# Expert routing of two mixture-of-experts layers in two halves of the tokens, with the first half routed inside the attention loop and the second half's results added in a later loop

## The edit

The 16 tiles of a layer are routed as two halves of 8, each with its own DRAM tensors and 23 blocks (16 and up to 7 part-filled), 46 in all. The first half's norm, transposes and gate logits are spread over late steps of the attention loop (step numbers of `route_step` are those of a tile at stage 10); its choice of experts stands at step 8 and its slots at step 9, which are the loop's steps 18 and 19 of 0 to 23. After the attention loop the second half goes the same way. GpSimd scatters the first half's rows after its attention work, then four of the second half's 16 scatters, and the other twelve one by one between the result stores of the first blocks. The first half's results are loaded once block 30's work is under way and added inside the block loop. In layer 2 the second half's results are added inside the attention loop of layer 3, at the end of its step 3, with the norm of those tiles behind them. In layer 3 the first half of the output is stored ahead of the last loads. The reciprocal root of the in-loop norms is a power on GpSimd in place of Newton steps on VectorE.

```diff
-EXPERTS, BLOCKS = 8, 39
...
+EXPERTS, HALF, HBLOCKS = 8, 8, 23
+BLOCKS = 2 * HBLOCKS
...
+        expert_rows = [[dram(f"expert_rows{L}{h}", HBLOCKS * P, ROW) for h in range(2)] for L in (2, 3)]
+        expert_results = [[dram(f"expert_results{L}{h}", 2 * HALF * P + HBLOCKS * P, DIM) for h in range(2)] for L in (2, 3)]
...
-                    pool.wait_ge(roots_ready, A.L - 1)
+                    pool.wait_ge(roots_ready, 1 if A.L == 2 else 2 if i.t < HALF else 3)
...
-            tile_steps(pool, body, 2)
+                step = route_step(at)
+                if step in (1, 5):
+                    quad_roots(pool, BLOCK[A.L], step // 4)
+                if step in (1, 2, 5, 6):
+                    norm_pair(pool, BLOCK[A.L], (1, 2, 5, 6).index(step))
+            tile_steps(pool, body, ATT_DEPTH)
...
-                    combine(dve, BLOCK[2])
-                    norm_roots(dve, 0, done=(roots_ready, 2))
+                    norm_roots(dve, 0, done=(roots_ready, 2), tiles=range(HALF))
...
+                if A.L == 3 and (i := at(0)) is not None and i.t == 3:
+                    combine(dve, BLOCK[2], (2, 3))
+                    for t in range(HALF, TILES):
+                        ins = dve.bn_stats(stats[:, 0, t, :], x[:, t, :])
+                    linked_ln(dve, ins)
+                    norm_roots(dve, 0, done=(roots_ready, 3), tiles=range(HALF, TILES))
+                step = route_step(at)
+                if step in (1, 5):
+                    aggregate_quad(dve, BLOCK[A.L], step // 4)
+                if step == 8:
+                    choose_experts(dve, BLOCK[A.L], 0)
+                if step == 9:
+                    place_rows(dve, BLOCK[A.L], 0)
             tile_steps(dve, body, ATT_DEPTH)
...
+                step = route_step(at)
+                if step in (2, 3, 6, 7):
+                    copy_pair(act, BLOCK[A.L], (2, 3, 6, 7).index(step))
+                if step == 8:
+                    copy_logits(act, BLOCK[A.L], 0)
+                if step == 9:
+                    choice_weights(act, BLOCK[A.L], 0)
...
+                    if pairs_turned_until(i.t + 2 - 10):
+                        pe.wait_ge(pair_copied, BLOCK[A.L].n * 8 + pairs_turned_until(i.t + 2 - 10))
...
+                step = route_step(at)
+                if step in (2, 3, 6, 7):
+                    pe.wait_ge(v_copied, A.base + min(step + 9, TILES))
+                    turn_pair(pe, BLOCK[A.L], (2, 3, 6, 7).index(step))
+                if step == 8:
+                    pe.wait_ge(v_copied, A.base + TILES)
+                    route_logits(pe, BLOCK[A.L], 0)
+                if step == 9:
+                    rank_rows(pe, BLOCK[A.L], 0)
...
+        def aggregate_quad(dve, B, q):
+            dve.wait_ge(x_stats, 16 * B.layer + 4 * q + 4)
+            for t in range(4 * q, 4 * q + 4):
+                ins = dve.bn_aggr(moments[:, 0, t, :], stats[:, 0, t, :])
+            ins.then_inc(quad_aggregated, 1)
+        def quad_roots(pool, B, q):
+            some = slice(4 * q, 4 * q + 4)
+            pool.wait_ge(half_cleared, 1)
+            pool.wait_ge(quad_aggregated, 2 * B.n + q + 1)
+            pool.tensor_scalar(quad_var[:, :], moments[:, 0, some, 1], EPS, None, ALU.add).then_inc(quad_var_ready, 1)
+            pool.wait_ge(quad_var_ready, 2 * B.n + q + 1)
+            pool.tensor_tensor(rstd[:, 0, some], quad_var[:, :], minus_half[:, :], ALU.pow).then_inc(quad_rooted, 1)
+            pool.wait_ge(quad_rooted, 2 * B.n + q + 1)
...
+        def norm_pair(eng, B, p):
+            for t in range(2 * p, 2 * p + 2):
+                ins = eng.tensor_scalar(xn_all[:, t, :], x[:, t, :], moments[:, 0, t, 0:1], rstd[:, 0, t:t + 1],
+                                        ALU.subtract, ALU.mult)
+            ins.then_inc(pair_normed, 1)
...
+        def turn_pair(pe, B, p):
+            pe.wait_ge(pair_normed, 8 * B.n + p + 1)
+            lag = 1 if p < 5 else 2
+            if 8 * B.n + p + 1 - lag > 0:
+                pe.wait_ge(pair_copied, 8 * B.n + p + 1 - lag)
+            for j in range(2):
+                last = pe.transpose(pair_bank(p)[:, P * j:P * j + P], xn_all[:, 2 * p + j, :], ident)
+            last.then_inc(pair_turned, 1)
...
+        def route_logits(pe, B, h):
+            pe.wait_ge(pair_copied, 8 * B.n + 4 * h + 4)
+            for j in range(HALF):
+                last = pe.matmul(ps[:, 7, 384 + 16 * j:400 + 16 * j], xT[:, HALF * h + j, :], gate_w[:, B.layer - 1, :], start=True, stop=True)
+            last.then_inc(logits_done, 1)
...
+        def choose_experts(dve, B, h):
+            E, some = EXPERTS, half_tiles(h)
...
+        def rank_rows(pe, B, h):
+            wide = HALF * EXPERTS
+            pe.wait_ge(logits_copied, 2 * B.n + h + 2)
+            pe.wait_ge(hits_ready, 2 * B.n + h + 1)
+            pe.matmul(ps[:, 7, 256:256 + wide], ones[:, :], counted[:, wide * h:wide * h + wide], start=True, stop=True)
+            pe.matmul(ps[:, 7, 256 + wide:256 + 2 * wide], above, counted[:, wide * h:wide * h + wide], start=True, stop=True).then_inc(ranked, 1)
...
+        def blocks_vector(dve, B):
+            W = B.wide
+            dve.wait_ge(x_stats, 16 * (B.layer + 1))
+            norm_roots(dve, 0, tiles=range(HALF, TILES))
+            for p in range(4, 8):
+                norm_pair(dve, B, p)
+            choose_experts(dve, B, 1)
+            place_rows(dve, B, 1)
             for s in range(BLOCKS + 2):
...
+                    j, k = (s - 34) % 4, (s - 34) // 4
+                    if k == 0:
+                        dve.wait_ge(y_loaded[j // 2], 32 * (B.n + 1))
+                    else:
+                        dve.wait_ge(added, 6 * B.n + j + 1)
+                    for t in range(2 * j, 2 * j + 2):
+                        ins = dve.tensor_tensor(x[:, t, :], x[:, t, :], y_rows[:, k, t, :], ALU.add)
+                    ins.then_inc(combined if k else added, 1)
+                if B.layer == 2 and 42 <= s < 46:
+                    dve.wait_ge(combined, s - 42 + 1)
+                    for t in range(2 * (s - 42), 2 * (s - 42) + 2):
+                        ins = dve.bn_stats(stats[:, 0, t, :], x[:, t, :])
+                    linked_route(dve, ins)
...
+        def combine(dve, B, groups):
+            for g in groups:
                 dve.wait_ge(y_loaded[g], 32 * (B.n + 1))
-                add_results(dve, B, g, 0).then_inc(added, 1)
-                dve.wait_ge(added, 3 * B.n + g + 1)
-                add_results(dve, B, g, 1).then_inc(combined, 1)
-            if B.layer == 2:
...
                 last.then_inc(w3_turned, 1)
             if L == 3:
-                pe.wait_ge(x_copied, 4 * L)
                 for e in range(2):
                     turn_expert(e)
-            pe.wait_ge(hits_ready, B.n + 1)
-            pe.matmul(ps[:, 4, 0:P], ones[:, :], counted[:, :], start=True, stop=True)
-            pe.matmul(ps[:, 4, P:2 * P], above, counted[:, :], start=True, stop=True).then_inc(ranked, 1)
+            pe.wait_ge(ranked, 2 * B.n + 1)
+            pe.wait_ge(owners_ready, 2 * B.n + 1)
+            for p in range(4, 8):
+                turn_pair(pe, B, p)
+            route_logits(pe, B, 1)
             if L == 3:
-                for e in range(2, EXPERTS):
+                for e in range(2, 4):
+                    turn_expert(e)
+            rank_rows(pe, B, 1)
+            if L == 3:
+                for e in range(4, EXPERTS):
                     turn_expert(e)
                 pe.wait_ge(w3_copied, EXPERTS)
             else:
                 pe.wait_ge(w2_loaded, 64)
-            pe.wait_ge(owners_ready, B.n + 1)
-            pe.wait_ge(logits_copied, L)
...
             def own(b):
+                if b == HBLOCKS:
...
+        def load_results(sp, B, h):
+            end = HBLOCKS * (h + 1) - 1
+            for r in range(4):
+                sp.wait_ge(y_stored[r], 16 * B.count(4, r, end - (end - r) % 4))
+            for g in range(2 * h, 2 * h + 2):
+                for k in range(2):
+                    sp.dma_start(y_rows[:, k, 4 * g:4 * g + 4, :],
+                                 B.by_token[h][k, :, 4 * (g % 2):4 * (g % 2) + 4, :]).then_inc(y_loaded[g], 16)
...
-            for r in range(4):
-                sp.wait_ge(y_stored[r], 16 * B.count(4, r, BLOCKS - 1 - (BLOCKS - 1 - r) % 4))
-            for g in (3, 0, 1, 2):
-                for k in range(2):
-                    sp.dma_start(y_rows[:, k, 4 * g:4 * g + 4, :], B.by_token[k, :, 4 * g:4 * g + 4, :]).then_inc(y_loaded[g], 16)
+                if b == 30:
+                    load_results(sp, B, 0)
+            if B.layer == 3:
+                sp.wait_ge(combined, 10)
+                for g in range(2):
+                    store_tokens(sp, g)
+            load_results(sp, B, 1)
...
         def blocks_pool(pool, B):
-            pool.wait_ge(rows_zeroed, 32)
-            pool.wait_ge(moe_xn, 4 * B.layer)
-            pool.wait_ge(slots_ready, B.n + 1)
```

(151 more changed lines are left out.)

139 lines of the change are left out of this document (63 added, 76 removed).

## The computation

```python
# layer 2, feed-forward: 8 experts, 2 of them for each token
logits = xt @ w_gate
top_logits, sel = jax.lax.top_k(logits, TOP_K)
probs = jax.nn.softmax(top_logits, axis=-1)
h = jax.nn.silu(jnp.einsum('td,edh->eth', xt, w1)) * jnp.einsum('td,edh->eth', xt, w3)   # 256 hidden
y = jnp.einsum('eth,ehd->etd', h, w2)
out = jnp.einsum('ktd,tk->td', y[sel.T, t_idx[None, :], :], probs)
# layer 3, feed-forward: 8 experts, top 2, weights are the scores themselves
scores = xt @ Wg.T
topk_scores, topk_idx = jax.lax.top_k(scores, TOP_K)
gate = jax.nn.silu(jnp.einsum('td,ehd->teh', xt, W1))                                     # 352 hidden
up = jnp.einsum('td,ehd->teh', xt, W2)
y = jnp.einsum('teh,edh->ted', gate * up, W3)
out = jnp.einsum('te,ted->td', w, y)          # w: the top scores at their experts
```

## Baseline

| what | value |
|---|---|
| median of 3 runs | 852.32 us (851.9 to 852.62) |
| the profiled execution, its own time | 853.84 us |
| span of the profiled execution | 851.8 us |
| busy PE / DVE / ACT / POOL | 70% / 63% / 43% / 31% |
| line 1596, 78 stores of results from GpSimd | 74.7 us busy, 957 ns each |
| line 1591, 64 scatters of rows from GpSimd | 61.7 us busy, 964 ns each |
| line 1522, 312 matmuls of the experts | 98.9 us busy |

### Its profile

One profiled execution on the slowest core, in us unless ns is written; L12 is line 12 of the kernel. 1 busy time (PEld: TensorE's weight loads), 2 busy tenths in 40 slices (PEclk: granted clock), 3 DMA queues, 4 the chain that ended last, 5 costly groups with the idle time before them and its releaser, 6 DMA issues.

```text
span 851.8 us, 17907 instructions
## 1 busy us (share of the span) xinstructions
PE 597.6 (70%) x5443; PEld 469.6 (55%) x5446; DVE 535.2 (63%) x2033; ACT 365.6 (43%) x944; POOL 268.3 (31%) x306
## 2 busy tenths in 40 slices
PE   0962748867999996998500399915998561399990
PEld 0750327756999983776400288813776451188870
DVE  4888976888777774899550166644899550155553
ACT  0656847832444433766100155503766131144440
POOL 4602730000000004442037355534442027434442
PEclk9985857978999995999755599965999755599995
DMA  5125032000000000000001222250000052222215
GB/s 151 27 74 222 1 104 62 2 7 10 23 18 18 18 0 1 3 3 3 1 20 54 60 72 75 61 165 1 3 3 2 2 136 89 59 55 62 62 39 157
DMA packets 47754, 40.94 MB, mean 48 GB/s; under 512 B 12350, under 2 KB 42332, under 8 KB 47420
## 3 DMA queue, kind: packets, MB, share of 16 engines
q1 hardware_dynamic: 43132, 30.41, 12.6%
q0 software_dynamic: 4544, 9.54, 3.4%
HBM read 23.95 MB, written 15.98 MB: 47 GB/s over the span
## 4 chain that ended last, share of the span: by engine, by line
PE 56%; DVE 17%; POOL 8%; issue 6%; ACT 3%; DMA 3%; SPq 0%; DVEq 0%; ACTq 0%; POOLq 0%
PE ps L1522 10%; POOL expert_rows L1591 7%; PE ps L1092 7%; PE ps L1532 5%; PE ps L696 5%; PE ps L706 3%; PE ps L1542 2%; PE ps L717 2%; PE ps L742 2%; PE ps L712 2%; PE ps L1111 2%; PE ps L1109 2%; PE ps L1110 2%; PE ps L747 2%; DMA x_split<-expert_results 2%
## 5 line engine op out<-in xcount | busy, mean ns | idle before, releaser
L1596 POOL DMA_INDIRECT expert_results<-space,b_to x78 | 74.7, 957 | 105.6 <-DVE b_to L1403 100.8
L1522 PE MATMUL ps<-w_block,space 128*128 x312 | 98.9, 440 | 0.0
L566 POOL TENSOR_SCALAR xn<-x,moments,rstd 128x128 f32<-128x128 f32 x32 | 25.4, 795 | 221.4 <-DVE rstd L557 220.0
L1249 DVE SCALAR_TENSOR_TENSOR x<-ps,ew,x 128x128 f32<-128x128 f32 x272 | 76.4, 343 | 28.2 <-PE ps L1092 25.1
L1591 POOL DMA_INDIRECT expert_rows<-sent,slot x64 | 61.7, 964 | 101.7 <-DVE slot L1385 82.9
L1506 PE MATMUL ps<-const,space 128*128 128x128 f32 x78 | 22.7, 292 | 80.5 <-DMA space<-expert_rows 79.2
L1407 DVE TENSOR_TENSOR space<-sg,ps 128x256 f32<-128x256 f32 (+1 forms) x78 | 36.8, 471 | 67.4 <-ACT sg L1462 65.2
L1092 PE MATMUL ps<-w_dn,space 128*128 128x128 f32 x544 | 73.2, 282 | 4.6 <-DVE space L1265 4.5
L1092 PEld LDWEIGHTS ps<-w_dn,space 128*128 128x128 f32 x544 | 69.1, 193 | 10.3 <-DVE space L1265 5.4
L1398 DVE SCALAR_TENSOR_TENSOR b_pick<-space,owner_f 128x4 f32<-128x4 f32 x78 | 16.7, 214 | 86.1 <-DMA space<-expert_rows 86.1
L1144 ACT ACTIVATE space<-ps 128x512 f32<-128x512 f32 x64 | 38.3, 598 | 58.3 <-PE ps L1111 57.9
(11 more groups left out here) (274 smaller groups left out, 1544.5 us busy)
## 6 DMA issues: line engine op xcount, KB each, us to landing
expert_rows<-w_block SPq DMA_DIRECT2D x2, 2632.5 KB, 10.9
space<-expert_rows SPq DMA_DIRECT2D x78, 67.5 KB, 1.9
x_split<-expert_results SPq DMA_DIRECT2D x16, 256.0 KB, 4.9
w_block<-in_L_ffn_w_dram SPq DMA_DIRECT2D x2, 1024.0 KB, 7.1
space<-in_L_ffn_w_dram SPq DMA_DIRECT2D x32, 64.0 KB, 1.8
space<-in_L_ffn_W_dram SPq DMA_DIRECT2D x32, 64.0 KB, 2.3
space<-in_L_ffn_W_dram SPq DMA_DIRECT2D x8, 176.0 KB, 2.7
expert_results<-space,b_to POOLq DMA_INDIRECT x78
```

The lines of the kernel that those rows point to most:

```text
L1249: last = dve.scalar_tensor_tensor(x[:, t, :], ps[:, BANK_Y[g % 2], P * j:P * j + P], ew[:, t, bass.ds(n.n, 1)], x[:, t, :], ALU.mult, ALU.add)
L1522: last = pe.matmul(ps[:, bank[s % 2], 0:W], b_xT[:, s % 2, :], w_up[:, bass.ds(expert[s], 1), W * k:W * k + W].rearrange("p a n -> p (a n) ...
L1596: pool.indirect_dma_start(B.results, to, b_y[:, b % 4, :], None).then_inc(y_stored[b % 4], 16)
```

## On the chip

New time over old: 0.957, so faster.

The changed kernel takes 815.93 us (median of 4 runs, 809.63 to 817.77) against 852.11 us (median of 4, 848.2 to 852.62): ratio 0.957, 95% interval 0.951 to 0.963, 36 us faster. The profiled execution took 817.77 us, its span is 816.0 us, 35.8 less than before.

What follows compares the result with a forecast made beforehand. GpSimd's row scatters, then the block loop, were taken to bound the kernel where the change acts. Terms -36 - 30 + 43 - 9 - 4 = -36 us, with 3 held back, gave 819 us, range 802 to 836.

Steps and rivals of the forecast that it cites:

- Scatters off the path: Before layer 2's blocks: first half's 16 scatters run while the second half is routed; blocks start about 36 us earlier.
- Routing the first half inside the attention: In the attention: choice and slots stop VectorE for about 8 us, transposes and copies cost 2 more.
- Layer 3 held back by the turning of its weights: Before layer 3's blocks: weight turns no longer hidden, start about 9 us later, run to about 708; gain only 30 us.
- Seven more blocks in each layer: In the block loops: seven added blocks cost 14 us in layer 2 and 17 us in layer 3.
- Scatters between the stores: In the block loops: twelve scatters make GpSimd's pace 2.54 us, costing 6 us in layer 2 and 2 in layer 3.
- adds in the loop: In the block loops: adding results there costs 2 us in each layer.
- Between the layers -9 net: From layer 2's last store: the 23.7 us gap falls to some 5, but adds and roots take VectorE 10 us inside attention.
- Tail -4: At the kernel's end: the tail with half the loads saves 4 us.
- 3 us held back for colder clocks: In the interrupted attention: 3 us of the summed gain withheld because clocks might run colder.
- The way to a slower kernel: Half routings stall every engine 20 us, layer 3's turns start late, loop at GpSimd's pace: 858 us; slower given 0.05.

## Review

### Why the prediction was right, and which steps missed

The forecast was 819 us with 802 to 836; measured were 815.9. **The main cause of the gain: of the 32 scatters of a layer that all stood ahead of its first block, the first half's sixteen now run beside the second half's routing, four of the second half's follow them, and twelve run between the stores of the first blocks. No block waits for more than the sixteen scatters of its own half.** With all 32 issued ahead of the first block and all else as in the changed kernel, it took 846.4 us, 0.996 of the kernel before. That one choice is worth 30 of the 36 us; all other gains and debits of the change nearly cancel.

The sum came out also because its misses cancel: against the forecast the two block loops cost 7 us less, the start of layer 3's blocks gained 5 less and the tail 3 less.

- **Scatters off the path, layer 2's blocks 36 us earlier: right to the microsecond, in part by luck.** Their rows were asked for at 444.67 in place of 480.64, 36.0 us earlier. The attention's end came 13.75 us later and not the forecast 10, of which the attention itself grew by 12.0 (VectorE's choice of experts and slots, put at 8, took 9.8) and 1.8 lay ahead of it. From there to the first block's rows it took 18.1 us in place of the forecast 21: the second half's routing took 22.0, but the last wait was the first half's sixteenth scatter, landed at 444.7, ahead of the routing's end at 448.6.
- **Routing the first half inside the attention: the forecast charged it, and did not price what it gives.** With its choice of experts and slots moved behind the loop the kernel took 829.7 us, 14 more. In the loop they fill waits of 3.7 and 1.5 us of the tail, and the first scatter leaves 9.3 us sooner.
- **Layer 3 held back by the turning of its weights (TensorE transposes them before its blocks can start): right mechanism, the gain of 30 us too high.** The forecast had the attention 9 us longer and then 30 us of turning. Without the 9.9 us of adding layer 2's results in that loop, the attention grew by 10.8 us, and from its end to the first block 33.6 us passed in place of 69.2 before: a gain of 24.8. The turns took from 653.3 to 686.0, 12 us past the routing's end at 674.3. No run here hides them, so that price is read from the trace alone.
- **Seven more blocks in each layer, 14 + 17 us: right.** In the kernel before seven more blocks added 13.5 and 16.3 us to the loops, 883.2 against 849.5 us in all.
- **Scatters between the stores, 6 and 2 us, and adds in the loop, 2 each: mis-sized.** The loops grew by 19.35 and 16.3 us where 22 and 21 were forecast. In layer 2 the loop was 6 us shorter without the scatters between stores, as forecast. In layer 3 it was 111.8 us with and without: its blocks are 2.3 us apart, two GpSimd issues take 2.53, and the lag of 3 us over twelve blocks is probably taken up by the four result buffers (argued, not tested). The adds show no cost: with them, and without scatters between the stores, the loops took 89.5 and 111.8 us; in the kernel before with 46 blocks, which has neither, 89.8 and 111.9.
- **Between the layers -9 net: right in the sum, wrong if read as what the split add earns.** The gap from the last store to the next attention shrank by 19.5 us, and the adds with their norm took 9.9 us in the loop, net -9.6. But with the second half added ahead of the attention the kernel took 817.7 us, its gap still shrank by 6.7 us, and the time from the last store to the next routing was 112.0 against 111.5 us. So most of the gain comes from adding the first half inside the block loop; the part that stands between two tiles of the last attention earns nothing that was measured.
- **Tail -4: mis-sized, -1.1.** The loads are halved, but the last four tiles are added by GpSimd, 3.44 us from 807.1 to 810.6, and that now comes last; before, GpSimd's tiles were loaded first and it was done ahead of VectorE.
- **3 us held back for colder clocks in the interrupted attentions: not tested by itself.** TensorE's granted clock was 0.88 in layer 2's attention against 0.89 before, and 0.83 in layer 3's against 0.89. In the kernel with all scatters ahead of the blocks layer 3's attention, with the same work in it, had 0.86 and was 3.1 us shorter, so a cost of that size is there. But the measured growth of the attentions, told above, has it in it already; without the 3 us the forecast sum is 816.
- **The way to a slower kernel, 858 us by routing that stalls all engines for 20 us and a loop at GpSimd's pace throughout**, did not come: the interrupted attentions grew by 12.0 and 20.7 us, 9.9 of the latter for the adds, and GpSimd's pace ruled only twelve blocks of one layer.

On the wait behind the last scatter: the changed kernel's trace has 2.29 us from the sixteenth scatter's issue in layer 2 to its landing. The Trainium skill, "DMA: Bandwidth & Descriptors", section "Anatomy of one DMA — SWDGE (gpsimd) path", puts about 2.0 us of fixed cost on a DMA issued from GpSimd, most of it completion, and the trace agrees with that. It is paid once; what loads the path is the 1.26 us from one issue to the next, paid for each.

### What to carry to other kernels

Where one engine issues a row of indirect DMAs ahead of a loop, split the tokens and let the loop start on the first part; then count what the split adds (here seven padding blocks a layer, 30 us, nearly as much as the net gain) and what had been hidden under the old wait (here the turning of weights, 12 us by the trace). Work moved into a loop whose engine is full comes back nearly at its full price (9.9 us of adds made it 9 to 12 us longer), unless it lands in the loop's tail, where waits of 5 us were free. Test each part by itself: taken back alone, one part of this change cost 30 us, one 14 and one nothing that could be measured.

### What the runs showed of the hardware that was not expected

Sixteen adds of two SBUF tiles took 3.69 us on VectorE while GpSimd was idle, and 5.05 us in the attention loop, where GpSimd worked beside it; there one of them lasted 1127 ns against a median of 284. The view of that line, 550 to 570 us, in the changed kernel, and 540 to 570 us in the kernel with the same adds ahead of the attention:

```profile
L1558 DVE TENSOR_TENSOR x<-x,x_split x16: 278/284/1127, 553.3 to 558.1; 128x128 f32<-128x128 f32 x16
```
```profile
L1555 DVE TENSOR_TENSOR x<-x,x_split x16: 281/284/293, 547.0 to 550.4; 128x128 f32<-128x128 f32 x16
```

The long one ran from 556.8 to 557.9, beside a GpSimd operation from 556.78 to 557.82; the next longest, 546 ns from 554.7, beside one from 554.65 to 555.11. So each of the two seems to have waited for a whole GpSimd instruction. The Trainium skill, "SBUF — State Buffer", section "SBUF: two separate sides", has the rule: a VectorE operation with two SBUF inputs and a GpSimd operation that reads SBUF take an exclusive lock for the whole instruction. The 1.4 us here agree with it. The run with the adds ahead of the attention took them away from GpSimd's work, but changed their place as well, so the cause is likely and not isolated.
